# Field-pair products of a recommendation tower on 8 cores: GpSimd in one fixed row, ScalarE sums nearer their products, another order of the last layers

### What is the reference?

```python
e = stack([tbl_f[ids[:, f]] for f in range(32)], axis=1)      # (1024, 32, 64)
p, q = e[:, ROW], e[:, COL]                                   # the 496 pairs of fields
kp = einsum('bpj,ipj->bpi', p, kernel)                        # kernel (64, 496, 64)
z = sum(kp * q, axis=-1)                                      # (1024, 496)
h = concatenate([z, dense_ctx], axis=1)                       # (1024, 512)
h = maximum(h @ W_top1 + b_top1, 0)                           # 512 -> 512
h = maximum(h @ W_top2 + b_top2, 0)                           # 512 -> 256
y = h @ W_top3                                                # 256 -> 1
```

### Which lines change?

GpSimd: the gathers no longer wait for units. All 26 stand in one row with a fill between each two for the first 16 and then one fold between each two (units 9 to 18); the folds of units 19 to 35 follow. Only units 27 to 35 are folded twice (before, 18 to 35). ScalarE: a unit's sums stand 2 units behind its product (3 from unit 12 on) instead of 6; its shares of the blocks change from 0.60, 0.50, 0.40, 0.31, 0.28 to 0.60, 0.45, 0.37, 0.34, 0.28. Look-ups of couples 3 and 5 stand earlier in TensorE's row, and VectorE builds all six matrices of ones before the first unit. At the end, the products of the rear half of layer 1 (outputs 2 and 3) for z blocks 0 and 1 move behind the last unit, into another PSUM bank; the copy of z block 2 stands one sum earlier; the empty products that run before the end become one instead of four; relu of layer 1 is done by ScalarE for the front half and by VectorE for the rear; layer 2 takes the halves in order of arrival.

```diff
-GATHER_FREE, GATHER_LEAD = 8, 5
-FOLD_BEHIND = 2
+GATHERED = [f for f in range(FIELDS) if f // 2 not in LOOKED]
+FOLDS_FROM = 16
...
-TWICE = list(range(FIRST_UNIT[PAIRS - GATHER_LEAD], NUNITS - LAST))
-FOLDED = list(range(8, FIRST_UNIT[10], 2)) + list(range(FIRST_UNIT[10], TWICE[0])) + TWICE
-ACT_LAG = 6
+BETWEEN = list(range(9, 9 + len(GATHERED) - FOLDS_FROM))
+BEHIND = list(range(BETWEEN[-1] + 1, NUNITS - LAST))
+TWICE = BEHIND[len(BEHIND) // 2:]
+FOLDED = BETWEEN + BEHIND
+ACT_SUMS_AFTER = {}
+for _u in range(NUNITS):
+    ACT_SUMS_AFTER.setdefault(min(_u + (2 if _u < 12 else 3), NUNITS - 1), []).append(_u)
...
-    _share = (0 if _u < EARLY else 0.60 if _u < FIRST_UNIT[5] else 0.50 if _u < FIRST_UNIT[8] else 0.40 if _u < TWICE[0]
-              else 0.31 if _u < NUNITS - LAST else 0.28)
+    _share = (0 if _u < EARLY else 0.60 if _u < FIRST_UNIT[5] else 0.45 if _u < FIRST_UNIT[8] else 0.37 if _u < BEHIND[0]
+              else 0.34 if _u < NUNITS - LAST else 0.28)
...
-FOLD_LAG = {u: 6 if u < NUNITS - 8 else 5 if u < NUNITS - 6 else 4 if u < NUNITS - 4 else 3 for u in FOLDED}
+FOLD_LAG = {u: 5 if u < BEHIND[0] else 6 if u < NUNITS - 8 else 5 if u < NUNITS - 6 else 4 if u < NUNITS - 4 else 3 for u in FOLDED}
...
+    if _k == 1:
+        IN_FRONT[0] += [("pair", 0), ("look", 1)]
     if _k in LOOKED:
-        IN_FRONT[FIRST_UNIT[_k]].append(("look", _k))
-        if _k == 1:
-            IN_FRONT[0] += [("pair", 0), ("warm", 2)]
         IN_FRONT[FIRST_UNIT[_k] + 1].append(("back", _k))
-    elif _k - 1 in LOOKED:
-        IN_FRONT[FIRST_UNIT[_k - 1]].append(("pair", _k))
+        if _k + 2 in LOOKED:
+            IN_FRONT[FIRST_UNIT[_k] + 1].append(("look", _k + 2))
     else:
         IN_FRONT[FIRST_UNIT[_k] - TURN_LEAD[_k]].append(("pair", _k))
...
-WARM_END = [2, 1, 1]
+WARM_BEGIN, WARM_END = 1, 1
+
+KEEP_Z2 = NUNITS - 2
+FRONT, REAR = [0, 1], [2, 3]
...
+        rear_ps = unit_ps[:, (last_slot + 1) % UNIT_SLOTS, 1, :].rearrange("p (m b) -> p m b", b=P)
+        h1_ps = [front_ps[:, 0, :], front_ps[:, 1, :], rear_ps[:, 0, :], rear_ps[:, 1, :]]
...
+            for i, f in enumerate(GATHERED):
+                if i >= FOLDS_FROM:
+                    fold(BETWEEN[i - FOLDS_FROM])
+                elif i > 0:
                     nc.gpsimd.memset(idle[:, :], 0.0).then_inc(idled, 1)
-                    idles += 1
-                    pool.wait_ge(idled, idles)
-                if second is not None:
-                    gather(second)
+                    pool.wait_ge(idled, i)
+                gather(f)
+            for u in BEHIND:
+                fold(u)
...
                 if u in Z_BEFORE:
-                    layer1(Z_BEFORE[u])
-            for i, passes in enumerate(WARM_END):
-                pe.wait_ge(prod_done, NUNITS - len(WARM_END) + 1 + i)
-                for n in range(passes):
-                    nc.tensor.matmul(warm_ps, zeros[:, 0:P], zeros[:, :], start=True, stop=True)
-            for q in range(len(Z_LAG), ZBLOCKS):
-                turn_z(q)
-                layer1(q)
+                    layer1(Z_BEFORE[u], FRONT)
+            pe.wait_ge(prod_done, NUNITS - UNIT_SLOTS + 1)
+            layer1(0, REAR)
+            layer1(1, REAR)
+            turn_z(2)
+            layer1(2, FRONT + REAR)
+            for n in range(WARM_END):
+                nc.tensor.matmul(warm_ps, zeros[:, 0:P], zeros[:, :], start=True, stop=True)
+            turn_z(3)
+            layer1(3, FRONT)
+            layer1(3, REAR)
...
-            for m in range(H2 // P):
-                for k in range(H1 // P):
-                    if m == 0:
-                        pe.wait_ge(h1_done, k + 1)
+            for k in FRONT + REAR:
+                pe.wait_ge(h1_done[k // 2], k % 2 + 1)
+                for m in range(H2 // P):
...
-                if u >= ACT_LAG:
-                    sum_unit(u - ACT_LAG)
-            for u in range(NUNITS - ACT_LAG, NUNITS):
-                if u == NUNITS - LAST:
-                    for q in range(len(Z_LAG), ZBLOCKS - 1):
-                        keep(("z", q))
-                sum_unit(u)
-            keep(("z", ZBLOCKS - 1))
+                    keep(turn)
+                for n in ACT_SUMS_AFTER.get(u, []):
+                    if n == KEEP_Z2:
+                        keep(("z", 2))
+                    sum_unit(n)
+            keep(("z", 3))
...
-            for m in range(H1 // P):
-                nc.scalar.activation(h1[:, m, :], h1_ps[:, m, :], ACT.Relu,
-                                     bias=b1_sb[:, m:m + 1]).then_inc(h1_done, 1)
+            for m in FRONT:
+                nc.scalar.activation(h1[:, m, :], h1_ps[m], ACT.Relu,
+                                     bias=b1_sb[:, m:m + 1]).then_inc(h1_done[0], 1)
...
-            for n in range(4):
+            for n in range(2 * len(LOOKED)):
                 find_ones(n)
             for u in range(NUNITS):
                 multiply(u)
-                if u == 0:
-                    for n in range(4, 2 * len(LOOKED)):
-                        find_ones(n)
...
+            dve.wait_ge(h1_ps_done, 2)
+            for m in REAR:
+                nc.vector.tensor_scalar(h1[:, m, :], h1_ps[m], b1_sb[:, m:m + 1], 0.0,
+                                        ALU.add, ALU.max).then_inc(h1_done[1], 1)
```

More of the change, by code:

```diff
@@ L129 @@
 Z_BEFORE = {BLOCK_LAST_UNIT[q] + lag: q for q, lag in enumerate(Z_LAG)}
-assert max(Z_BEFORE) < NUNITS and BLOCK_LAST_UNIT[-1] == NUNITS - 1 > BLOCK_LAST_UNIT[-2]
+assert max(Z_BEFORE) < NUNITS and BLOCK_LAST_UNIT[3] == NUNITS - 1 > BLOCK_LAST_UNIT[2] and ZBLOCKS == 4
 for _u, _q in Z_BEFORE.items():
     IN_FRONT[_u].append(("z", _q))
-TURNS = [x for u in range(NUNITS) for x in IN_FRONT[u] if x[0] not in ("look", "warm")]
-TURNS += [("z", q) for q in range(len(Z_LAG), ZBLOCKS)]
-WARM_BEGIN = 1
-WARM_END = [2, 1, 1]
+TURNS = [x for u in range(NUNITS) for x in IN_FRONT[u] if x[0] != "look"]
+TURNS += [("z", 2), ("z", 3)]
+WARM_BEGIN, WARM_END = 1, 1
+KEEP_Z2 = NUNITS - 2
+FRONT, REAR = [0, 1], [2, 3]
+assert len(FRONT + REAR) == H1 // P
 W2_COLS = H1 // P * H2
@@ L185, in build @@
         turn_ps = ctx.enter_context(nc.psum_tensor("turn_ps", [P, 512], f32))
-        h1_ps = ctx.enter_context(nc.psum_tensor("h1_ps", [P, H1 // P, P], f32))
+        front_ps = ctx.enter_context(nc.psum_tensor("front_ps", [P, H1 // P // 2, P], f32))
         ids_loaded = sem("ids_loaded")
@@ L213, in build @@
         h1_ps_done = sem("h1_ps_done")
-        h1_done = sem("h1_done")
+        h1_done = [sem("h1_done0"), sem("h1_done1")]
         h2_ps_done = sem("h2_ps_done")
@@ L227, in build @@
         ids_ps = [unit_ps[:, UNIT_SLOTS - 1, 0, 0:2 * P], unit_ps[:, UNIT_SLOTS - 1, 1, 0:(2 * len(LOOKED) - 2) * P]]
-        look_ps = h1_ps[:, 0, :]
+        look_ps = front_ps[:, 0, :]
         def dve_blocks(u, half=EMBED):
@@ L392, in turn_z, with layer1 @@
                 nc.tensor.transpose(turn_bank, z[:, q * P:(q + 1) * P], ident[:, :]).then_inc(turned, 1)
-            def layer1(q):
+            def layer1(q, outputs):
                 wait_pieces(("w1", q * H1 // PIECE))
                 pe.wait_ge(kept, TURNS.index(("z", q)) + 1)
-                for m in range(H1 // P):
-                    last = nc.tensor.matmul(h1_ps[:, m, :], w1_sb[:, q, m * P:(m + 1) * P], z_t[:, q, :],
-                                            start=q == 0 and m == 0, stop=q == ZBLOCKS - 1, skip_group_check=True)
+                for m in outputs:
+                    last = nc.tensor.matmul(h1_ps[m], w1_sb[:, q, m * P:(m + 1) * P], z_t[:, q, :],
+                                            start=q == 0 and m in (FRONT[0], REAR[0]), stop=q == ZBLOCKS - 1,
+                                            skip_group_check=True)
                 if q == ZBLOCKS - 1:
@@ L419, in _ @@
                         turn_back(n)
-                    elif kind == "warm":
-                        warm(n)
                     else:
@@ L425, in _ @@
                 if u in Z_BEFORE:
-                    layer1(Z_BEFORE[u])
-            for i, passes in enumerate(WARM_END):
-                pe.wait_ge(prod_done, NUNITS - len(WARM_END) + 1 + i)
-                for n in range(passes):
-                    nc.tensor.matmul(warm_ps, zeros[:, 0:P], zeros[:, :], start=True, stop=True)
-            for q in range(len(Z_LAG), ZBLOCKS):
-                turn_z(q)
-                layer1(q)
+                    layer1(Z_BEFORE[u], FRONT)
[9 more added lines that the diff above has]
+            layer1(3, REAR)
             pe.wait_ge(w2_loaded, 16)
             pe.wait_ge(prod_done, NUNITS)
-            for m in range(H2 // P):
-                for k in range(H1 // P):
-                    if m == 0:
-                        pe.wait_ge(h1_done, k + 1)
+            for k in FRONT + REAR:
+                pe.wait_ge(h1_done[k // 2], k % 2 + 1)
+                for m in range(H2 // P):
                     last = nc.tensor.matmul(h2_ps[m], w2_sb[:, k, m * P:(m + 1) * P], h1[:, k, :],
```

(21 more changed lines are left out.)

### What did one profiled run look like?

One profiled execution on the slowest core, in us unless ns is written; L12 is line 12 of the kernel. 1 busy time (PEld: TensorE's weight loads), 2 busy tenths in 40 slices (PEclk: granted clock), 3 DMA queues, 4 the chain that ended last, 5 costly groups with the idle time before them and its releaser, 6 DMA issues.

```text
span 86.4 us, 1445 instructions; the slowest of 8 cores (79.5 to 86.4 us)
## 1 busy us (share of the span) xinstructions
PE 67.0 (78%) x362; PEld 34.1 (39%) x362; DVE 57.0 (66%) x84; ACT 53.7 (62%) x404; POOL 60.9 (70%) x90
## 2 busy tenths in 40 slices
PE   2995999699019998709299979986959999946791
PEld 2225947438014342205054313332316853415670
DVE  3079407857004799965986999999999868940010
ACT  5400022120021089959999999999999799996421
POOL 3778878878723788794968999999999999700000
PEclk9999999999955589999985899999999999999999
DMA  0597786998869698887778587671000000000000
GB/s 10 113 277 205 185 198 166 298 185 266 245 147 296 116 239 250 195 272 138 249 196 273 159 209 273 184 261 55 0 0 4 0 8 0 0 0 0 0 0 0
DMA packets 4444, 12.25 MB, mean 142 GB/s; under 512 B 1074, under 2 KB 1075, under 8 KB 4436
## 3 DMA queue, kind: packets, MB, share of 16 engines
q1 hardware_dynamic: 3604, 11.31, 43.8%
q0 software_dynamic: 832, 0.85, 7.5%
HBM read 12.16 MB, written 0.00 MB: 141 GB/s over the span
## 4 chain that ended last, share of the span: by engine, by line
ACT 51%; PE 30%; another core or an unknown queue 7%; issue 5%; DVE 4%; DVEq 0%; ACTq 0%
ACT prod L472 46%; PE unit_ps L382 7%; PE h_ps L336 6%; PE unit_ps L406 4%; PE h_ps L398 4%; DVE ones L543 3%; PE unit_ps L441 2%; PE unit_ps L358 2%; ACT field_t L461 2%; PE unit_ps L325 1%; PE turn_ps L348 1%; PE turn_ps L343 1%; ACT z_t L461 1%; ACT field_t L456 1%
## 5 line engine op out<-in xcount | busy, mean ns | idle before, releaser
L521 DVE TENSOR_TENSOR prod<-unit_ps,rows 128x896 f32<-128x896 f32 (+5 forms) x36 | 37.2, 1040 | 15.5 <-PE unit_ps L382 14.2
L382 PE MATMUL unit_ps<-k_sb,field_t 64*128 64x448 f32 (+5 forms) x144 | 36.5, 614 | 11.4 <-ACT field_t L461 5.2
L472 ACT ACTIVATE prod<-prod 128x64 f32<-128x64 f32 x186 | 44.7, 248 | 0.1
L472 ACT ACTIVATION_READ_ACCUMULATOR prod<-prod 128x1 f32 x186 | 36.1, 194 | 0.1
L262 POOL DMA_INDIRECT rows<-tbl_dram,idx x26 | 24.8, 955 | 12.0 <-PE unit_ps L382 5.3
L382 PEld LDWEIGHTS unit_ps<-k_sb,field_t 64*128 64x128 f32 x144 | 13.2, 207 | 25.1 <-ACT field_t L461 9.8
L270 POOL TENSOR_TENSOR prod<-prod 128x320 f32<-128x320 f32 (+3 forms) x25 | 20.3, 817 | 0.1
L536 DVE TENSOR_REDUCE z<-prod 128x10 f32<-128x160 f32 (+10 forms) x37 | 14.6, 409 | 0.0
L456 ACT COPY field_t<-h_ps 128x128 f32<-128x128 f32 x3 | 0.8, 266 | 15.9 <-PE h_ps L336 9.4
L275 POOL TENSOR_TENSOR prod<-prod 128x160 f32<-128x160 f32 (+2 forms) x18 | 9.3, 519 | 1.4
L543 DVE TENSOR_TENSOR ones<-unit_ps,numbers 128x1024 f32<-128x1024 f32 x6 | 7.0, 1216 | 2.3 <-PE unit_ps L325 2.3
(11 more groups left out here) (32 smaller groups left out, 30.2 us busy)
## 6 DMA issues: line engine op xcount, KB each, us to landing
k_sb<-kmat_dram SPq DMA_DIRECT2D x14, 512.0 KB
look_table<-tbl_dram SPq DMA_DIRECT2D x3, 512.0 KB
w_sb<-w_dram SPq DMA_DIRECT2D x2, 512.0 KB
k_sb<-kmat_dram SPq DMA_DIRECT2D x3, 256.0 KB
w_pack<-w_dram SPq DMA_DIRECT2D x1, 516.0 KB, 6.8
rows<-tbl_dram,idx POOLq DMA_INDIRECT x26, 4.0
idx<-ids_dram SPq DMA_DIRECT2D x1, 20.0 KB, 1.7
look_idx<-look_ids_dram SPq DMA_DIRECT2D x1, 3.0 KB
```

The lines of the kernel that those rows point to most:

```text
L382: last = nc.tensor.matmul(unit_ps[:, u % UNIT_SLOTS, n, 0:(r1 - r0) * EMBED], field_t[half, k, :], k_sb[half, cols], start=True, stop=True)
L472: last = nc.scalar.activation(terms, terms, ACT.Copy, accum_out=z[:, col:col + 1])
L521: nc.vector.tensor_tensor(prod[:, u % PROD_SLOTS, :, 0:r1 - r0, :].rearrange("p h r j -> p h (r j)"), unit_ps[:, u % UNIT_SLOTS, :, 0:n], ...
```

### How long did it take before?

| | |
|---|---|
| time, median of 3 runs | 88.36 us (88.3 to 90.68) |
| profiled execution | 88.23 us |
| its span, slowest core (core 5) | 86.4 us |
| spans of cores 0 to 7 | 82.3, 79.5, 82.0, 83.1, 84.6, 86.4, 82.5, 85.5 us |
| mean granted TensorE clock, cores 0 to 7 | 0.938, 0.979, 0.958, 0.959, 0.960, 0.941, 0.979, 0.960 |
| core 5 busy: PE, DVE, ACT, POOL | 67.0, 57.0, 53.7, 60.9 us |
| core 5 busy from 30 to 80 us: PE, DVE, ACT, POOL | 40.52, 42.33, 47.18, 39.70 us |
| chain that ended last, core 5 | ACT sums (L472) 46%, PE unit products (L382) 7%, PE look-ups (L336) 6%, an unknown queue 7% |

### What was predicted before the run?

The prediction took ScalarE to set the pace on the slowest core, with VectorE next. From 88.36 us it took off 2.5 us for the moved sums and 0.5 us at the end: 85.4 us, range 83.2 to 88.1.

### Did it help?

Change in run time: -7.2%.

| | before | after |
|---|---|---|
| time, median of 6 runs | 89.31 us (88.3 to 91.44) | 82.16 us (81.52 to 84.51) |
| ratio after / before | | 0.928, 95% interval 0.915 to 0.942 |
| spans, cores 0 to 7 | 82.3, 79.5, 82.0, 83.1, 84.6, 86.4, 82.5, 85.5 | 79.9, 79.5, 77.2, 76.7, 77.3, 79.1, 75.9, 76.5 |

The kernel is 7.2% faster: 82.16 us, where 85.4 us was forecast in a range from 83.2 us. The forecast started from 88.36 us for the kernel before, which took 89.31 us in the runs beside the kernel after.

What follows compares the result with a forecast made beforehand.

Steps and rivals of the forecast that it cites:

- ScalarE sets the pace and has a hole between 20 and 30 us: Slowest core: ScalarE's 44.7 us of sums set the pace; filling its hole ends it 4 to 5 us sooner.
- VectorE is next, so 2.5 us are left: VectorE, with only some 4 us idle from 30 to 80 us, limits ScalarE's gain to 2.5 us.
- VectorE's added work: Eight or nine rear units folded once instead of twice lengthen VectorE's reductions, about 1.3 us together.
- The wait for an unknown queue, if it stays: A 6.47 us wait; with pair 5's look-up ahead of unit 3 it holds one more unit back, within the 2.5 us.
- GpSimd stays off the path: GpSimd saves nine second folds, gets six more fills and does not set the time.
- six more fills: Extra work forecast for GpSimd by the change, beside nine second folds saved; no time given.
- The shared relu: At the end, the first relu starts after half of the last layer-1 product (1.14 us), saving 0.5 us.
- The way to the other side: Fewer empty products let TensorE's clock fall at the end: tail some 3 us longer, 89.9 us; chance of slower 0.08.

### Why was the forecast right in its direction and too small?

**The main cause.** On the cores that set the time, the last sums of z came sooner, in two ways. The last product (VectorE's multiplication of the last unit) started sooner, on core 5 at 69.0 instead of 73.6 us; and the last sum followed it after 3.2 instead of 5.3 us, as ScalarE and GpSimd no longer had a backlog. From there to the end it took 6.9 instead of 7.5 us. Three parts of the change were each needed: ScalarE sums two or three units behind the products instead of six; GpSimd has one fixed row and folds 9 units twice instead of 18; z block 2 is turned beside the last product, where it was turned only behind it and four passes of empty products, while ScalarE had to copy it before its last sums. With any one of them put back alone the kernel took 87.44, 86.83 and 87.33 us instead of 82.16 us (before: 89.31 us); the last of these put back the whole old end, and with the old layers, but the early turn and one pass of empty products, it took 83.48 us. The close sums alone on the kernel before gave 87.47 us; close sums with GpSimd's new row, but with the old start and the old end, 88.44 us; all three, with the old start and the old layers, 85.22 us. Such parts don't add: each alone shows the next limit.

**ScalarE sets the pace and has a hole between 20 and 30 us: right.** ScalarE worked 0.70 us there before and 8.40 us after, at an unchanged 45 us of sums. The forecast let it end 4 to 5 us sooner; on core 5 its last sum ended at 72.1 instead of 78.9 us, 6.8 us sooner.

**"VectorE is next, so 2.5 us are left": the step that failed.** This term of the sum was too small: ScalarE's last sum ended 6.8 us sooner on core 5, and 5.9 us sooner from slowest core to slowest core (73.0 instead of 78.9 us). VectorE's added work was sized well: its reductions took 1.0 us more on core 5 (15.6 after 14.6 us; 1.3 us forecast), and products 24 to 32 took 10.46 us instead of 9.52 us on every core. From product 12 to VectorE's last sum core 5 took 36.7 us before and 36.3 us after, so VectorE did set the pace there and let only 0.4 us go. But its idle time had been counted from 30 us on only, some 4 us. Between 20 and 30 us it was idle for 6.4 us of 10 before and 2.8 us after. On core 5 product 4 started 2.7 us sooner, product 12 4.4 us sooner (35.5 instead of 39.9 us), and VectorE's last sum ended at 71.8 instead of 76.6 us: 4.8 us, nearly twice the 2.5 us. ScalarE's last sum then followed 0.3 us behind it instead of 2.3 us.

**"The wait for an unknown queue, if it stays": it did not stay.** The forecast had seen this wait on core 5 and counted nothing for its end. Before, the copy of the third look-up came 3.8 us behind the recorded end of its products on core 5, 1.7 to 3.3 us on cores 4, 6 and 7, and 0.05 us on cores 0 to 3; and from product 4 to product 12 cores 4 to 7 took 11.9 to 13.9 us, the others 10.1 us. After, no copy came later than 0.5 us, and all eight cores took 11.1 to 11.2 us. This goes with GpSimd's row: with that row and its folds alone put back, four cores again waited 0.9 to 2.4 us and took 12.3 to 16.8 us between products 4 and 12, the other four 11.2 us. The new start does not explain it: with the old start put back the copy came after 0.3 us at most, and the kernel took 82.97 us, 0.8 us more. How GpSimd's row holds four cores back stays open.

**"GpSimd stays off the path": wrong.** Besides the above, the forecast looked at core 5 only. On core 0 before, the last product started at 66.2 us, and GpSimd folded until 71.2 us; the last sums of VectorE waited for it. After, it folded for 1.5 us behind the start of the last product instead of 5.0 us. The nine second folds that went away cost 0.52 us each, 4.7 us together, which is enough for that; the folds and the row were only put back together, so their shares are not shown. The "six more fills" of the forecast are none: 15 fills stand in both traces.

**What the forecast did not see: z block 2.** ScalarE does its work in the order in which it stands, so a copy that waits holds every sum behind it. With the old end put back, ScalarE stood idle for 2.65 us ahead of that copy with its last ten pieces still to do (in the kernel before only four pieces stood behind the copy). The Trainium skill, page "Perfetto Trace Analysis", section "Tensor Engine Instruction (MATMUL, LD_WEIGHTS)", says that ScalarE, VectorE and GpSimd take instructions strictly first in, first out; the trace agrees: the last product had ended at 69.1 us, and its sums ran only behind the copy, which started at 71.1 us. That order cost nothing on core 5 while ScalarE was late anyway; it became the limit when the sums moved up.

**The shared relu: 0.5 us forecast, 0.6 us measured** (7.5 to 6.9 us from the last sum to the end, both at full clock; layer 2's new order is in it). The rear products behind the last unit gave another 0.6 us ahead of that: product 36 started 5.65 us after product 32 instead of 6.3 us. The forecast had not counted it.

**The way to the other side.** It was feared that with fewer empty products the clock would fall in the end. In the kernel after it did not: with four passes on core 0 before, TensorE had 0.50 in the last stretch, and 9.9 us passed from the last sum to the end; with one pass after, all eight cores took 6.9 to 7.0 us. Late sums go with a lower clock: with the sums six units behind, TensorE worked 1.29 us in 5 us and got a mean of 0.66 in the next 5 us, and with the old end layer 2's 16 products took 3.75 us at 0.50 against 2.02 us. The Trainium skill, page "TensorE: Matmul & The Clock Gate", section "What's actually happening", says that the throttled clock is the resting state and activity releases it; the trace agrees, with 0.66 behind the 5 us that held 1.29 us of work. But this is not the whole account. Before, cores 4 to 7 kept the full clock with the last sum 5.3 us behind the last product; and with one pass of empty products, the old start and the old layers, two of eight cores took 8.8 and 8.9 us instead of 7.5 us from the last sum to the end, with that sum as early as on the others. So what the fewer passes alone do to the clock stays open. On core 0, 3.0 us of tail came back by the clock and by the relu together.

### What carries over to other kernels?

When several in-order engines feed one last step, list for each core how long after the last product each engine finishes. The gain of moving one engine up is capped by the next in that list, and by any copy that stands ahead of its last pieces. Read the fast cores too: here they ended on another engine than the slowest one, and beside them the waits of the slow cores stand out as something that can go. Count the room of the engine that is next from the start of the hole that is to be filled, not from where the chain begins.

### What was not expected of the hardware?

The same 32 products of the second look-up took 3.59 us on core 0 and 1.97 us on core 3 in one execution of the kernel after, at a granted clock that the profile's rows give as 1.00 on both (timelines of both):

```profile
13.78 3.59 PE L333 MATMUL front_ps<-ones,look_table 128*64 128x128 f32 x32
```

```profile
12.31 1.97 PE L333 MATMUL front_ps<-ones,look_table 128*64 128x128 f32 x32
```

Core 0 started product 4 at 24.7 us and ended its span at 79.9 us, core 3 at 21.7 and 76.7 us: the 3 us lost there stayed to the end, and these cores set the time. The kernel after runs no empty products behind the first look-up, where before had two passes. In the five profiled kernels with the old start, these two passes included, the products took 1.97 us on all 40 cores; in the six with the new start they took 3.5 to 3.7 us on 11 of 48. With the old start put back alone the kernel still took 82.97 us: product 4 started at 22.0 to 23.6 us on every core, but from there to product 12 it took 12.2 to 12.7 us instead of 11.15 us. Whether two passes in the new start would win the 3 us back was not tried.
